# Two buffers of gated values and a new order of work in the blocks behind the experts

### Which function is being tuned?

```python
x = _layernorm(x + _L0_ffn_ref(...))          # sum over two experts per token
# _L1_attn_ref:
x = x + diag_ssm(rmsnorm(x, n1_w), a, b, out_w, out_b)
x = x + gated_mlp(rmsnorm(x, n2_w), w1_w, w1_b, w2_w, w2_b, w3_w, w3_b)
# gated_mlp: g = silu(x @ w2.T + w2_b); u = x @ w1.T + w1_b
#            return (g * u) @ w3.T + w3_b
x = _layernorm(x + ...)                        # input of the local attention
```

### What does the change do?

hm gets two buffers, used by turns, so a block's gate products wait for the last product of the block before the previous one. The tiles sgf and hf are placed before the attention's own tiles, no longer beside them. Each engine's loop gets a new order: on TensorE a block's last product opens the next step, behind one turn, and the turn of the second norm stands between the gate products 2 and 3; VectorE takes the fourth gate product one step later, behind the combining; GpSimd adds the output bias one step later and waits for the combining before it and before the fourth root; ScalarE's second norm moves one step later, as do the copies of a finished block. The fills stand in GpSimd's step NS + 2. No operation is added or left out.

```diff
--- before.py
+++ after.py
@@ -276,7 +276,7 @@
         u_cm = sb("u_cm", [P, 2, 512], at=rt)
         y_cm = sb("y_cm", [P, 2, 512], at=rt)
         sg = sb("sg", [P, 2, 512], at=rt)
-        hm = sb("hm", [P, H1, 512], at=rt)
+        hm = sb("hm", [P, 2, H1, 512], at=rt)
         xo = sb("xo", [P, 2, 4, C], at=rt)
         rt.close()
 
@@ -298,6 +298,8 @@
         rotl = sb("rotl", [P, 4, TB, DH], at=lo)
         yl = sb("yl", [P, 2, 4, C], at=lo)
         xl = sb("xl", [P, 2, 4, C], at=lo)
+        sgf = sb("sgf", [P, HF, 512], at=lo)
+        hf = sb("hf", [P, HF, 512], at=lo)
         la = ExitStack()
         hs = sb("hs", [P, 2, P], at=la)
         sqb = sb("sqb", [P, 2, INNER], at=la)
@@ -317,8 +319,6 @@
         vodd = sb("vodd", [P, VSLOTS, INNER], at=la)
         qkT = sb("qkT", [P, PAIRS, WINDOW + (KSLOTS + 2) * P], at=la)
         la.close()
-        sgf = sb("sgf", [P, HF, 512], at=lo)
-        hf = sb("hf", [P, HF, 512], at=lo)
         lo.close()
 
 
@@ -861,19 +861,24 @@
                 for t in (qkT, vodd):
                     ch.link(pool.memset(t[:], 0.0))
                 pool.nop().then_inc(late_filled, 1)
-            for s in range(NS + 5):
-                if 1 <= s <= NS:
+
+            for s in range(1, NS + 5):
+                if 2 <= s < NS + 2:
+                    if s < NS + 1:
+                        pool.wait_ge(added, 2 * s)
+                    with_out_bias(s - 2)
+                if 3 <= s < NS + 3:
+                    third_rstd(s - 3)
+                if s <= NS:
                     both_rstds(s - 1)
-                if s == 1:
-                    fill_late()
-                if s >= 5:
-                    fourth_rstd(s - 5)
                 if 2 <= s < NS + 2:
                     with_last_bias(s - 2)
-                if 1 <= s <= NS:
-                    with_out_bias(s - 1)
-                if 2 <= s < NS + 2:
-                    third_rstd(s - 2)
+                if s >= 5:
+                    if s < NS:
+                        pool.wait_ge(added, 2 * (s + 1))
+                    fourth_rstd(s - 5)
+                if s == NS + 2:
+                    fill_late()
             for l in range(L2):
                 def step(i, r, q, proj, scores, output, late):
                     n, u = l * NT + i, r % 2
@@ -1100,31 +1105,30 @@
                 act.wait_ge(xlT_done, n + 1 + 1)
                 act.activation(h_all[0:64, b, h * 512:h * 512 + 512], PS[0:64, 5, :], ACT.Copy)
                 act.activation(h_all[64:P, b, h * 512 + 1:h * 512 + 513], PS[64:P, 5, :], ACT.Copy).then_inc(h_ready, 1)
-            for s in range(1, NS + 5):
-                if 4 <= s < NS + 4:
+            for s in range(1, NS + 6):
+                one, two, four_in, five = s <= NS, 3 <= s < NS + 3, 4 <= s < NS + 4, 5 <= s < NS + 5
+                if two:
+                    second_norm(s - 3)
+                if s >= 6:
+                    shifted_block(s - 6)
+                    kept_block(s - 6)
+                if four_in:
+                    silu(s - 4, 2)
+                if two:
+                    mlp_input(s - 3)
+                if four_in:
                     silu(s - 4, 3)
-                if 3 <= s < NS + 3:
-                    mlp_input(s - 3)
-                if s <= NS:
+                if one:
                     norms(s - 1)
-                if 3 <= s < NS + 3:
+                    scaled(s - 1)
+                if two:
                     silu(s - 3, 0)
-                if s <= NS:
-                    scaled(s - 1)
-                if s >= 5:
+                if five:
                     normed_block(s - 5)
-                if 3 <= s < NS + 3:
+                if one:
+                    scan_input(s - 1)
+                if two:
                     silu(s - 3, 1)
-                if s >= 5:
-                    kept_block(s - 5)
-                if s <= NS:
-                    scan_input(s - 1)
-                if 2 <= s < NS + 2:
-                    second_norm(s - 2)
-                if 3 <= s < NS + 3:
-                    silu(s - 3, 2)
-                if s >= 5:
-                    shifted_block(s - 5)
 
             def to_shifted(b, h, base):
 
@@ -1473,7 +1477,7 @@
                 wait(pe, z_added, n + 1)
                 for t in range(4):
                     for k in range(H1):
-                        mm = pe.matmul(PS[:, 4, t * P:(t + 1) * P], hm[:, k, t * P:(t + 1) * P], w3[:, k, :],
+                        mm = pe.matmul(PS[:, 4, t * P:(t + 1) * P], hm[:, n % 2, k, t * P:(t + 1) * P], w3[:, k, :],
                                        start=(k == 0), stop=(k == H1 - 1))
                 mm.then_inc(mlp_done, 1)
             def turn_block(n):
@@ -1483,20 +1487,21 @@
             for s in range(2, NS + 6):
                 if s < NS + 2:
                     turn_norms(s - 2)
+                if 5 <= s < NS + 5:
+                    mlp_out(s - 5)
+                if s >= 6:
+                    turn_block(s - 6)
                 if 4 <= s < NS + 4:
                     gates_up(s - 4, 2)
-                if s >= 6:
-                    turn_block(s - 6)
+                if 3 <= s < NS + 3:
+                    turn_second(s - 3)
                 if 4 <= s < NS + 4:
                     gates_up(s - 4, 3)
                 if s < NS + 2:
                     ssm_out(s - 2)
                 if 3 <= s < NS + 3:
-                    turn_second(s - 3)
                     gates_up(s - 3, 0)
                     gates_up(s - 3, 1)
-                if 4 <= s < NS + 4:
-                    mlp_out(s - 4)
 
             def turned_inputs(src, ready, count, base):
                 with pe.Fori(0, B) as b:
@@ -1861,8 +1866,8 @@
             def gate(n, t):
                 dve.wait_ge(u_done, n * H1 + t + 1)
                 dve.wait_ge(silu_done, n * H1 + t + 1)
-                wait(dve, mlp_done, n)
-                dve.scalar_tensor_tensor(out=hm[:, t, :], in0=PS[:, 2 + t % 2, :], scalar=gu_b[:, 0, t:t + 1],
+                wait(dve, mlp_done, n - 1)
+                dve.scalar_tensor_tensor(out=hm[:, n % 2, t, :], in0=PS[:, 2 + t % 2, :], scalar=gu_b[:, 0, t:t + 1],
                                          in1=sg[:, t % 2, :], op0=ALU.add, op1=ALU.mult).then_inc(gate_done, 1)
 
             def add_mlp(n):
@@ -1879,26 +1884,27 @@
             for s in range(NS + 4):
                 if s < NS:
                     combine(s)
+                if s >= 4:
+                    gate(s - 4, 3)
                 if 2 <= s < NS + 2:
                     residual(s - 2)
                     norm_stats(dve, ch, x3[:, (s - 2) % 2, :, :], st6e, mve, (s - 2) % 2, var2_ready)
+                if s < NS:
+                    norm_stats(dve, ch, yin[:, s % 2, :, :], st6d, mvd, s % 2, var1_ready)
+                if 2 <= s < NS + 2:
                     after_ssm(s - 2)
                 if 3 <= s < NS + 3:
                     gate(s - 3, 0)
-                if s < NS:
-                    norm_stats(dve, ch, yin[:, s % 2, :, :], st6d, mvd, s % 2, var1_ready)
+                if 1 <= s <= NS:
+                    scan(s - 1)
                 if s >= 4:
                     add_mlp(s - 4)
                 if 3 <= s < NS + 3:
                     gate(s - 3, 1)
-                if 1 <= s <= NS:
-                    scan(s - 1)
-                if 3 <= s < NS + 3:
-                    gate(s - 3, 2)
                 if s >= 4:
                     block_stats(s - 4)
                 if 3 <= s < NS + 3:
-                    gate(s - 3, 3)
+                    gate(s - 3, 2)
             dve.wait_ge(late_loaded, 16 * 11)
             dve.wait_ge(late_filled, 1)
             ch.link(dve.tensor_scalar(qks[:, :, 0, :], qks[:, :, 0, :], QK_SCALE, None, ALU.mult))
```

### Where does the old version spend its time?

One profiled execution on the slowest core, in us unless ns is written; L12 is line 12 of the kernel. 1 busy time (PEld: TensorE's weight loads), 2 busy tenths in 40 slices (PEclk: granted clock), 3 DMA queues, 4 the chain that ended last, 5 costly groups with the idle time before them and its releaser, 6 DMA issues.

```text
span 2100.7 us, 43580 instructions
## 1 busy us (share of the span) xinstructions
PE 1803.0 (86%) x13432; PEld 954.8 (45%) x13432; DVE 1529.7 (73%) x2895; ACT 1302.1 (62%) x3248; POOL 916.2 (44%) x903
## 2 busy tenths in 40 slices
PE   5899999999999997779948869999879599899793
PEld 2122222222222226678825536666556366666561
DVE  3888888887889945545558558888846388888466
ACT  2587787877878884345536557777733577776431
POOL 3422000000000003777566368998801388899212
PEclk8899999999999997799969989999989799999897
DMA  4444332322233213222120211111100011111000
GB/s 113 99 99 107 65 65 68 73 55 57 61 69 71 51 32 113 74 73 75 57 65 24 90 23 27 30 26 29 31 1 0 10 32 25 30 30 26 11 0 40
DMA packets 116281, 106.54 MB, mean 51 GB/s; under 512 B 19552, under 2 KB 89312, under 8 KB 115616
## 3 DMA queue, kind: packets, MB, share of 16 engines
q1 hardware_dynamic: 111520, 95.12, 19.8%
q0 software_dynamic: 4608, 9.48, 1.3%
HBM read 43.63 MB, written 44.01 MB: 42 GB/s over the span
## 4 chain that ended last, share of the span: by engine, by line
PE 52%; POOL 15%; DVE 12%; issue 10%; ACT 8%; DMA 1%; SPq 1%; DVEq 0%; POOLq 0%; ACTq 0%
PE PS L1287 11%; PE PS L1300 10%; PE PS L1261 6%; POOL rqk L885 4%; POOL qkr L891 4%; DVE mx L1647 3%; PE PS L1609 3%; PE PS L1423 3%; POOL qkr L897 2%; POOL xbuf L801 2%; ACT pbuf L1151 2%; PE PS L1617 2%; PE PS L1431 2%; PE PS L1468 2%; PE PS L1544 2%
## 5 line engine op out<-in xcount | busy, mean ns | idle before, releaser
L1647 DVE TENSOR_REDUCE mx<-PS 128x2 f32<-128x1024 f32 x512 | 603.2, 1221 | 109.7 <-PE PS L1261 107.7
L946 ACT ACTIVATE probs<-PS 128x512 f32<-128x512 f32 x1024 | 550.5, 597 | 166.2 <-PE PS L1287 161.3
L1287 PE MATMUL PS<-qst,kst 75*128 75x512 bf16 (+1 forms) x1024 | 315.6, 389 | 17.2 <-issue 10.9
L729 POOL CAST mparts<-mneg 128x16 bf16<-128x16 f32 x32 | 6.3, 196 | 642.7 <-DVE mneg L1651 642.7
L1300 PE MATMUL PS<-probs,vaug 128*32 128x512 f32 x2048 | 275.3, 610 | 0.1
L1151 ACT ACTIVATE pbuf<-PS,nb 128x128 f32<-128x128 f32 x512 | 183.1, 388 | 66.6 <-DVE nb L1949 66.6
L885 POOL TENSOR_TENSOR rqk<-rin,neghalf 128x16 f32<-128x16 f32 x64 | 208.1, 3251 | 5.3
L1521 PE MATMUL PS<-wl,hs 128*128 128x512 f32 x384 | 188.5, 628 | 9.0 <-DVE prod L1937 5.0
L1261 PE MATMUL PS<-kst,qst 64*128 64x512 bf16 x1024 | 167.3, 393 | 24.9 <-DMA kst<-parts_dram 9.5
L1287 PEld LDWEIGHTS PS<-qst,kst 75*128 75x128 bf16 (+1 forms) x1024 | 66.9, 98 | 263.2 <-ACT probs L946 226.5
L897 POOL TENSOR_TENSOR qkr<-qkr,rqk 128x512 f32<-128x512 f32 x128 | 156.2, 1240 | 11.4 <-POOL qkr L891 11.4
(11 more groups left out here) (253 smaller groups left out, 3365.6 us busy)
## 6 DMA issues: line engine op xcount, KB each, us to landing
xbuf<-zeros SPq DMA_DIRECT2D x48, 516.0 KB, 7.6
veven<-vodd SPq DMA_DIRECT2D x129, 128.0 KB, 2.3
qst<-parts_dram SPq DMA_DIRECT2D x288, 32.0 KB
kst<-parts_dram SPq DMA_DIRECT2D x288, 32.0 KB
xt<-xbuf SPq DMA_DIRECT2D x80, 64.5 KB, 1.8
parts_dram<-parts SPq DMA_DIRECT2D x6, 768.0 KB, 5.1
wpk<-in_moe_w SPq DMA_DIRECT2D x16, 256.0 KB, 4.7
yg<-ybuf SPq DMA_DIRECT2D x16, 256.0 KB, 3.2
```

The source lines that it names most:

```text
L946: act.activation(probs[:, s % 2, h, :], PS[:, score_bank(u, s, h), :], ACT.Exp).then_inc(exp_done, 1)
L1287: pe.matmul(PS[:, score_bank(u, s, h), :], kst[rows, u, h, kt * P:(kt + 1) * P], qst[rows, u, h, 512 * half:512 * half + 512], start=True, ...
L1647: dve.tensor_reduce(mx[:, half, k % 2, h:h + 2, k % 8 // 2], PS[:, bank:bank + 2, :], AX.X, ALU.max, negate=True).then_inc(ring_used, 1)
```

### How long did it take before?

| | before |
|---|---|
| median of 3 runs | 2102.64 us (2098.29 to 2105.67) |
| profiled execution | 2102.57 us, span 2100.7 us |
| PE busy, whole span | 1803.0 us (86%) |
| DVE busy, whole span | 1529.7 us (73%) |
| 1112 to 1142 us: PE, DVE, ACT, POOL busy | 26.33, 27.37, 20.53, 19.52 us |
| 1142 to 1172 us: PE, DVE, ACT, POOL busy | 26.76, 23.98, 21.81, 21.40 us |
| granted clock in both stretches | 1.00 |

### What was predicted before the run?

The prediction took TensorE and VectorE, both close to their limit and waiting in turn, to bound the steps, then TensorE's 13.3 us. Full steps 5 us, draining about 3 and fills about 4 made 12 us: 2091 us, 8 in 10 between 2083 and 2100.

### What happened to the run time?

Faster: a run takes 0.68% less time than it did.

The changed kernel takes 2089.68 us (median of 5 runs, 2082.14 to 2092.07), against 2102.64 us before: a ratio of 0.9932, 95% interval 0.9913 to 0.9952. It is faster by 12.96 us.

The account below looks back on a forecast made before the run.

Parts of the forecast that it names:

- Faster, 2091 us: Whole kernel: predicted at 2091 us, 12 us saved in all; chance 0.72 of being faster by over 0.3%.
- The fills (GpSimd's zeroing of two tiles) give about 4 us: Pipeline filling: fills of 2.87 and 1.81 us, moved behind the last blocks into GpSimd's idle time, give about 4 us.
- The combining gives back up to 2 us of VectorE a step: VectorE's combining: GpSimd's additions wait until it is over, returning up to 2 us a step, to about 11.6 us work.
- The buffer's wait is 0.60 us a step: First gate product: TensorE stands 0.60 us until the last product releases the buffer; two buffers and moved turns remove this.
- TensorE's 13.3 us is the floor: Pipeline steps: with the waits removed, TensorE's work of 13.3 us a step is the lower limit.
- 3 us from the three draining steps: Three draining steps at the pipeline's end: about 3 us saved, since only the TensorE waits go there.
- Full steps of 13.7 us: Four full steps mid-pipeline: about 13.7 us each, 1.2 us saved per step, 5 us together.
- The strongest way to the other side: Last gate product behind a combining holds TensorE's next gate: 1.5 us lost a step, kernel 2110 us; slower: 0.05.

### Why was the prediction right, and where its terms were off?

The main cause: in the blocks behind the experts each of the four full steps (from one block's last product to the next's, while blocks still enter) had been held to about 15 us by loops through several engines, and the three draining steps behind them by the loop from the last product over the single buffer and VectorE's gated values back to TensorE; the change opens these loops together, so that TensorE works nearly without a wait. In two full steps before, about 30 us, the chain of waits ran 18.4 us on end over VectorE alone. TensorE's standing time in the seven steps fell from 12.38 us (98.29 us long, 85.91 busy) to 3.20 us (85.21 long, 82.01 busy), and the steps by 13.08 of the 13.50 us that the stretch (from the first combining to the local attention's first matmul) lost. The kernel went from 2102.64 to 2089.68 us, ratio 0.9932 [0.9913, 0.9952].

That the parts need each other is shown by undoing each in the changed kernel. With one buffer of gated values again, the stretch took 7.99 us more; with GpSimd's loop in its old order, 8.05 us; with VectorE's loop in its old order, 6.44 us; with the second norm's turn back behind the gate products, 4.19 us. These add up to 26.7 us, twice the gain, because several loops were about equally long: any one of them, closed again, brings much of the time back. (3.3 of the 8.05 us are a fallen clock, see below; and the run with VectorE's old order kept GpSimd's waits for the combining, which lie on its loop.) And two buffers with the earlier turn, put alone into the kernel before, left it where it was (0.9996 [0.9984, 1.0008]), as did two buffers with the new orders of TensorE and ScalarE (0.9988 [0.9976, 1.0000]). The new orders of VectorE and GpSimd were not tried in the kernel before without the rest.

Point by point:

- *Faster, 2091 us.* Right: the likeliest case was 12 us less, and it was 12.96. Two terms were too small (full steps 5 against 6.91, draining steps 3 against 6.17) and one was too large (fills 4 against 1.03), so the agreement of the sum owes something to luck.
- *The fills (GpSimd's zeroing of two tiles) give about 4 us.* Mis-sized. With the fills put back into GpSimd's first step the stretch took 1.03 us more. The fills take 4.67 us, but without them GpSimd waits 1.99 us for ScalarE's norm there before it can add the bias and go on:

```profile
1065.74 1.26 POOL L852 TENSOR_TENSOR xo<-x,ob_row 128x512 f32<-128x512 f32 x1 [1.99 <-ACT x L1052]
```

  The second block's roots come 2.94 us earlier for it, counted from the first combining, the first gate product 2.16, the first block's last product 1.04. The term took the length of the work that was moved; what counts is how much of it arrives at the next point where engines meet.
- *The combining gives back up to 2 us of VectorE a step.* Nearly right in size: its second half took 3.17 us under two of GpSimd's additions and 1.14 us without. But one addition then ran under its first half, which rose from 1.13 to 1.70 and 1.76 us in two blocks, so the three combinings in the full steps took 12.90 us before and 8.01 after, 1.63 us less each. It was also on the path, as the run with GpSimd's old order shows: the combining took 3.16 us again and TensorE stood 2.46 us for the gated value behind it. GpSimd's two explicit waits, however, which the prediction named as the means, did nothing: without them the stretch took 143.92 us against 143.79. GpSimd's order is what keeps most of the additions away. The Trainium skill says in "SBUF — State Buffer", section "Who interferes with whom", that a VectorE instruction with two SBUF inputs contends with a GpSimd instruction that reads SBUF. The trace agrees: the combining has two such inputs and stretches, while a gated value, one input of which comes from PSUM, took 0.75 us with GpSimd's addition starting under it.
- *The buffer's wait is 0.60 us a step.* The wait was there, but its length is no price for the buffer. In the four full steps before, VectorE stood for the last product in two places only, in the three draining steps long; the waits are total, times, longest, first for the full, then for the draining steps:

```profile
DVE hm L1865 <- PE PS L1476: 1.9, 2, 1.7
```

```profile
DVE hm L1865 <- PE PS L1476: 15.5, 3, 7.6
```

  So in a full step the buffer mostly came free about when VectorE's own list had got that far, and a second buffer with the earlier turn gave nothing there (60.12 us against 60.14). With everything else in place, one buffer again cost 7.99 us, and VectorE stood up to 6.4 us a step for the last product. The prediction took the wait's length where the loop's counts.
- *TensorE's 13.3 us is the floor.* Too high by 0.6 us: the last full step, whose chain is TensorE alone, took 12.65 us. The busy time of 13.3 us was taken from steps with waits; the same 268 products of the four full steps were busy 53.09 us before and 50.87 after, 13.27 and 12.72 us a step.
- *3 us from the three draining steps.* Mis-sized, 6.17 us: TensorE's waits there were worth more (it stood 5.33 us before and 0.84 after, 4.49 us less), 0.44 us is a turn that moved ahead of these steps, and most of the rest is busy time that goes with the waits. Two buffers and the earlier turn alone took 1.39 us off these steps, with the new orders of TensorE and ScalarE 4.55.
- *Full steps of 13.7 us.* Near: 13.31 us on average, 6.91 us less in four steps where 5 were forecast.
- *The strongest way to the other side*, TensorE's next gate waiting for the gated value behind the combining. It is there, 1.01 and 1.06 us in the two middle full steps, but it costs part of the gain and not more; with GpSimd's old order, and so the combining stretched as well, it becomes 2.46 us.

The 8.05 us that GpSimd's old order costs are two things. TensorE stood 4.66 us more in the full steps, for the gated value behind the stretched combining. And in the last three of them its products were busy 3.32 us longer, at a granted clock of 0.93, 0.91 and 0.94 of 2.4 GHz instead of 1.00: the clock fell to 1.2 GHz for a while behind waits of 2.46 and 2.25 us. The profiled execution took 2097.68 us, the median 2097.59; whether the clock falls in each execution no run shows.

### What carries over to other kernels?

In a software pipeline over several engines, ask of a step not which engine is busiest but which loop closes it: follow the chain from one block's last product to the next one's and list every engine on it. If several loops are about equally long, a change that opens only one of them measures as no change, though it is needed; try them together before dropping any. And a wait's length in the profile is no price for taking it away: the same buffer was worth nothing in a full step while another loop was as long, and 7.99 us once the others were open. Last, compare the granted clock of two runs before putting a difference down to their order of work.

### What did the runs show of the hardware?

A wait costs TensorE more than its length. The products of one gate quarter (four matmuls in the profile) took 1.96 us on the chain when they came after a wait and 1.72 us when TensorE had gone on without one, at the same granted clock of 1.00 (2.4 GHz); the first line is of the kernel before, behind a gap of 0.15 us, the second of the kernel after:

```profile
1159.88 1.96 PE PS L1468 x4
```

```profile
1169.23 1.72 PE PS L1472 x4
```

That is 0.24 us for each wait, long or short. (From the quarter's first product to the next product it is 1.79 against 1.72 us; the rest is the overlap with the products before the wait, whose ends the profile models.) The steps add up with it: 12.65 us without a wait, and 12.65 + 1.01 + 0.24 = 13.90 and 12.65 + 1.06 + 0.24 = 13.95 us for the two full steps that took 13.89 and 13.95. In the seven steps 17 quarters came after a wait before and 3 after; these 14 times 0.24 us, and the turn of 0.44 us that moved out, are 3.80 of the 3.90 us by which TensorE's busy time fell. So busy time read from steps with waits overstates the floor: the same 268 products took 53.09 us with the waits of before and 50.87 with those of after.

Behind two longer waits the clock fell as well. With GpSimd's old order TensorE stood 2.46 and 2.25 us for a gated value, and each time the granted clock fell from 2.4 to 1.2 GHz within 1.3 us of its going on; the three steps around these places had 0.93, 0.91 and 0.94 and cost 3.32 us of busy time more than in the changed kernel, where the waits were 1.06 us at most and the clock stayed at 1.00. A wait of 2.31 us one step earlier in the same run went by without it, as did waits of up to 1.79 us in the full steps of the other runs.
